# Reordered loads and key copies at the start of grouped attention, with function tables touched ahead and memory maxima taken by chunk

**Trace summary.** The page is one execution under the profiler, slowest core; times in us unless marked ns, Lnnn a source line. Parts: engine busy times, 40 slices in busy tenths (PEclk is TensorE's granted clock), DMA queues, the critical chain, the costliest instruction groups (busy, mean ns, idle before and its releaser), DMA issues. The chain is left out here.

```text
span 822.9 us, 12829 instructions; the slowest of 8 cores (814.4 to 822.9 us)
## 1 busy us (share of the span) xinstructions
PE 679.2 (83%) x4214; PEld 512.6 (62%) x4214; DVE 462.3 (56%) x1088; ACT 412.1 (50%) x792; POOL 311.5 (38%) x320
## 2 busy tenths in 40 slices
PE   4369999999986799378999859874789999999958
PEld 3247778777664577245555428643567777787646
DVE  3266876767852333568677322224646778777650
ACT  5146677766543156124656630122467666676532
POOL 5326676867610060420100000002437776767400
PEclk9589999999996899666999968997889999999988
DMA  7600111111102500152430010104411111111000
GB/s 166 216 22 21 42 41 32 31 31 33 41 1 102 198 18 1 52 65 29 47 39 9 1 42 11 54 40 129 116 30 32 31 32 41 42 31 41 11 1 14
DMA packets 21200, 39.81 MB, mean 48 GB/s; under 512 B 4752, under 2 KB 17040, under 8 KB 20368
## 3 DMA queue, kind: packets, MB, share of 16 engines
q1 hardware_dynamic: 21136, 38.99, 19.8%
HBM read 21.72 MB, written 0.26 MB: 27 GB/s over the span
## 5 line engine op out<-in xcount | busy, mean ns | idle before, releaser
L689 POOL TENSOR_TENSOR L_attn_sums<-L_attn_sums,L_attn_probs 128x512 f32<-128x512 f32 (+1 forms) x154 | 197.6, 1283 | 85.7 <-ACT L_attn_probs L1004 79.4
L1004 ACT ACTIVATE L_attn_probs<-L_attn_ps_s,bias 128x512 f32<-128x512 f32 (+1 forms) x208 | 139.8, 686 | 100.0 <-PE L_attn_ps_s L876 96.3
L875 PE MATMUL L_attn_ps_s<-L_attn_qx,L_attn_kx 128*128 128x256 f32 (+1 forms) x416 | 114.8, 301 | 10.4 <-ACT L_attn_probs L1004 5.8
L851 PE MATMUL L_attn_ps_x<-L_attn_kx,L_attn_qx 128*128 128x402 f32 x256 | 99.4, 398 | 21.1 <-issue 15.8
L876 PE MATMUL L_attn_ps_s<-L_attn_qo,L_attn_ko 128*128 128x256 f32 (+1 forms) x416 | 107.5, 283 | 0.0
L889 PE MATMUL L_attn_ps_u<-L_attn_probs,L_attn_v_sb 128*64 128x256 f32 (+1 forms) x832 | 100.5, 385 | 0.0
L875 PEld LDWEIGHTS L_attn_ps_s<-L_attn_qx,L_attn_kx 128*128 128x128 f32 (+1 forms) x416 | 77.6, 187 | 23.1 <-ACT L_attn_qo L993 8.0
L1090 DVE CUSTOM_DVE_ANT_0 Bw<-L_attn_ps_x,Bw 128x402 f32<-128x402 f32 x128 | 73.4, 573 | 28.3 <-PE L_attn_ps_x L851 25.1
L1090 DVE CUSTOM_DVE_ANT_0 L_attn_unread<-L_attn_ps_x,Bw 128x402 f32<-128x402 f32 x128 | 73.8, 576 | 24.2 <-PE L_attn_ps_x L851 20.9
L1080 DVE TENSOR_TENSOR L_attn_kx<-L_attn_ps_k,L_attn_ko 64x402 fp32r<-64x402 f32 x128 | 73.5, 574 | 21.1 <-ACT L_attn_ko L979 18.9
L851 PEld LDWEIGHTS L_attn_ps_x<-L_attn_kx,L_attn_qx 128*128 128x128 f32 x256 | 49.8, 198 | 46.3 <-issue 27.6
(11 more groups left out here) (287 smaller groups left out, 1196.6 us busy)
## 6 DMA issues: line engine op xcount, KB each, us to landing
L_attn_kx<-L_attn_ko SPq DMA_DIRECT2D x128, 100.5 KB, 2.2
W<-in_L_mlp_w SPq DMA_DIRECT2D x4, 1024.0 KB, 12.7
L_cross_kx<-A SPq DMA_DIRECT2D x32, 100.5 KB, 3.5
Bw<-in_L_w_wo SPq DMA_DIRECT2D x2, 1024.0 KB, 10.9
A<-in_L_w_wq SPq DMA_DIRECT2D x2, 896.0 KB, 11.1
A<-in_L_w_wk SPq DMA_DIRECT2D x2, 448.0 KB, 7.7
ctx_rows<-in_ctx SPq DMA_DIRECT2D x1, 832.0 KB, 7.4
ctxT<-in_ctxT SPq DMA_DIRECT2D x4, 201.0 KB, 4.7
```

What stands on the lines that cost most here:

```text
L689: eng.tensor_tensor(total, total, tile, ALU.add).then_inc(added_up, 1)
L851: pe.matmul(ps_x[n % 2][:, 0:w], qx[j % 2][:, at:at + P], kx[j % 2][h][:, c:c + w], start=True, stop=True).then_inc(rated, 1)
L875: pe.matmul(out, kx[j % 2][h][:, keys], qx[j % 2][:, cols], start=True, stop=False)
L1004: act.activation(probs[0:w, n % RING, :], ps_s[n % 2][0:w, :], ACT.Exp, bias=bias[0:w, k:k + 1]).then_inc(exped, 1)
```

**Old kernel.**

| | us |
|---|---|
| Time, median of 3 runs (lowest to highest) | 834.77 (830.31 to 843.47) |
| The profiled execution's own time | 824.7 |
| Its span on the slowest core | 822.9 |
| TensorE busy in it | 679.2 (83%) |
| VectorE busy | 462.3 (56%) |
| ScalarE busy | 412.1 (50%) |
| GpSimd busy | 311.5 (38%) |

**Reference program.**

```python
# L0 and L3, per batch element
q = layernorm(x) @ Wq * 64 ** -0.5
k, v = split(ctx @ Wkv)                      # 16 heads of 64, 1601 keys
attn = softmax(where(mask, q @ k.T, -inf))
x = x + tanh(attn_gate) * (attn @ v) @ Wo
x = x + tanh(ff_gate) * gelu(layernorm(x) @ W1) @ W2
# L1: rms norms, causal self attention with two experts' weights, cross attention over ctx, silu MLP
# L2
proj = ctx @ W_mem.T
mem = softmax(h @ proj.T / 16) @ proj
h = rmsnorm(h + sigmoid([h, mem] @ W_gate + b) * mem)
```

**Modification.** In the first layer each chunk of the context is loaded with the first pair's piece of a weight behind it, and the masks' and gates' loads follow. The rest of the q, k and v weights, the output weights and the expert masks' inputs are issued behind the first pair's key copies, and the MLP weights, in both layers, behind the second pair's. The second pair's queries and first chunk of keys are made in the first pair's rating. A one-element activation ("touch") is put where a later function's table can be loaded ahead. The memory stage takes maxima by chunk and joins them, and the second tile's scores wait by chunk.

```diff
+def touch(act, st, function):
+    act.activation(st.scratch[:, :], st.zero[:, :], function)
...
@@ memory_attention_phase
             def scores(b, par, qt):
-                pe.wait_ge(maxed, 2 * b + qt + 1)
-                for c, w in SCORE_CHUNKS:
-                    ins = pe.matmul(ps_s[:, c:c + w], ...)
-                ins.then_inc(scored, 1)
+                for i, (c, w) in enumerate(SCORE_CHUNKS):
+                    n = len(SCORE_CHUNKS) * (2 * b + qt) + i
+                    if n >= len(SCORE_CHUNKS):
+                        pe.wait_ge(chunk_maxed, n - len(SCORE_CHUNKS) + 1)
+                    pe.matmul(ps_s[:, c:c + w], ...).then_inc(scored, 1)
...
             def rowmax(b, qt):
-                dve.tensor_tensor_reduce(out=probs[qt][:, :], in0=ps_s[:, 0:S], ..., accum_out=negmax[:, qt:qt + 1]).then_inc(maxed, 1)
+                for i, (c, w) in enumerate(SCORE_CHUNKS):
+                    dve.wait_ge(scored, len(SCORE_CHUNKS) * (2 * b + qt) + i + 1)
+                    dve.tensor_tensor_reduce(out=probs[qt][:, c:c + w], ..., accum_out=parts[:, qt, i:i + 1]).then_inc(chunk_maxed, 1)
+                dve.wait_ge(chunk_maxed, len(SCORE_CHUNKS) * (2 * b + qt + 1))
+                dve.tensor_reduce(negmax[:, qt:qt + 1], parts[:, qt, :], AX_X, ALU.min).then_inc(maxed, 1)
...
@@ grouped_attention_phase, sync
             if first:
                 load_first(sp, st, io)
-                for chunk ...: ctxT chunk
-                rest = load_qkv_ahead(sp, st, io, n)
-            if first:
-                mask, mask_row
-                masks.load(sp)
-                load_qkv_rest(sp, rest)
-                load_wo_ahead(sp, st, io, n)
-            load_mlp_ahead(sp, st, io, n)
+                pieces, rest = qkv_pieces(st, io, n)
+                for chunk ...: ctxT chunk, then load_all(sp, pieces[chunk - 1:chunk] if chunk else [])
+                mask_row, mask, gates
             for j in range(NJ):
                 for chunk, (c, w) in enumerate(EVEN_CHUNKS):
                     sp.wait_ge(hi_ready, HG * (CHUNKS * j + chunk + 1))
                     for h in range(HG):
                         sp.dma_start(kx[j % 2][h]..., ko[j % 2][h]...).then_inc(k_repeated[chunk], 16)
+                if first and j == 0:
+                    load_all(sp, rest)
+                    load_wo_ahead(sp, st, io, n)
+                    masks.load(sp)
+                if j == 1:
+                    load_mlp_ahead(sp, st, io, n)
...
@@ tensor
                     if (chunk, h) in FIRST_V_AT:
                         make_v(0, FIRST_V_AT[chunk, h])
+                    if (chunk, h) == (2, 0):
+                        make_q(1)
+                    if (chunk, h) == (3, 1):
+                        make_k(1, 0)
...
-                if more:
+                if j and more:
                     make_q(j + 1)
...
-                    if more and k in K_AT:
+                    if more and k in K_AT and (j or k):
                         make_k(j + 1, K_AT[k])
...
@@ scalar
             if first:
-                act.wait_ge(st.gates_loaded, 16)
-                tanh of the gates
+                touch(act, st, ACT.Sqrt)
             norm.root(act)
+            if first:
+                ctx_high(0)
...
             copy_k(0, 3)
-            for part in range(1, V_PARTS):
+            take_v(0, 1)
+            if first: tanh of the gates
+            touch(act, st, ACT.Exp)
+            for part in range(2, V_PARTS):
                 take_v(0, part)
+            copy_q(1)
+            copy_k(1, 0)
             place_tops(0)
...
+            touch(act, st, ACT.Sqrt)
             take_u(NJ - 1)
```

More of the change, by code:

```diff
@@ L92, in load_first @@
     sp.dma_start(st.ident[:, :], io["ident"]).then_inc(st.ident_loaded, 16)
-    sp.dma_start(st.gates[:, 0, :], io["gates"].to_broadcast([P, 4])).then_inc(st.gates_loaded, 16)
 def load_mlp_ahead(sp, st, io, n):
@@ L148, in wait, with qkv_pieces @@
         self.eng.wait_ge(self.sem, self.count)
-def load_qkv_ahead(sp, st, io, n):
+def qkv_pieces(st, io, n):
     flat = st.A[:, :, :].rearrange("p a c -> p (a c)")
@@ L156, in load_qkv_ahead, with load_all @@
     to_k, to_v = flat[:, 8 * D:12 * D], flat[:, 12 * D:16 * D]
[L157 to L165, removed]
+    loaded, others = st.qkv_first[n], st.qkv_loaded[n]
+    first = [(to_k[:, 0:P], wk[:, 0:P], loaded["k"]), (to_v[:, 0:2 * P], wv[:, 0:2 * P], loaded["v"]),
+             (to_q[:, :, 0:P], wq[:, :, 0:P], loaded["q"])]
+    rest = [(to_k[:, P:], wk[:, P:], others), (to_v[:, 2 * P:], wv[:, 2 * P:], others), (to_q[:, :, P:], wq[:, :, P:], others)]
+    return first, rest
+def load_all(sp, pieces):
+    for to, source, loaded in pieces:
         sp.dma_start(to, source).then_inc(loaded, 16)
@@ L310, in memory_attention_phase @@
         negmax = ph.sb("negmax", [P, 2])
+        parts = ph.sb("parts", [P, 2, len(SCORE_CHUNKS)])
         rowsum = ph.sb("rowsum", [P, 2, 2])
@@ L339, in memory_attention_phase @@
         mem_ready = ph.sem("mem_ready")
+        chunk_maxed = ph.sem("chunk_maxed")
         norm = Norm(ph, st, "plain", ps_t)
@@ L364, in scores @@
                 pe.wait_ge(g_copied, b + 2)
-                pe.wait_ge(maxed, 2 * b + qt + 1)
-                for c, w in SCORE_CHUNKS:
-                    ins = pe.matmul(ps_s[:, c:c + w], g_sb[par][:, qt * P:(qt + 1) * P], ctxT[par][:, c:c + w],
-                                    start=True, stop=True)
-                ins.then_inc(scored, 1)
+                for i, (c, w) in enumerate(SCORE_CHUNKS):
+                    n = len(SCORE_CHUNKS) * (2 * b + qt) + i
+                    if n >= len(SCORE_CHUNKS):
+                        pe.wait_ge(chunk_maxed, n - len(SCORE_CHUNKS) + 1)
+                    pe.matmul(ps_s[:, c:c + w], g_sb[par][:, qt * P:(qt + 1) * P], ctxT[par][:, c:c + w],
+                              start=True, stop=True).then_inc(scored, 1)
             def make_g(b):
@@ L439, in rowmax @@
             def rowmax(b, qt):
-                dve.wait_ge(scored, 2 * b + qt + 1)
                 dve.wait_ge(turned, NG * (2 * b + qt + 1))
                 dve.sem_inc(dve_passed, 1)
-                dve.tensor_tensor_reduce(out=probs[qt][:, :], in0=ps_s[:, 0:S], in1=zeros[:, :], scale=-1.0, scalar=BIG,
-                                         op0=ALU.add, op1=ALU.min, accum_out=negmax[:, qt:qt + 1]).then_inc(maxed, 1)
+                for i, (c, w) in enumerate(SCORE_CHUNKS):
+                    n = len(SCORE_CHUNKS) * (2 * b + qt) + i
+                    dve.wait_ge(scored, n + 1)
+                    dve.tensor_tensor_reduce(out=probs[qt][:, c:c + w], in0=ps_s[:, c:c + w], in1=zeros[:, c:c + w], scale=-1.0,
+                                             scalar=BIG, op0=ALU.add, op1=ALU.min, accum_out=parts[:, qt, i:i + 1])\
+                        .then_inc(chunk_maxed, 1)
+                dve.wait_ge(chunk_maxed, len(SCORE_CHUNKS) * (2 * b + qt + 1))
+                dve.tensor_reduce(negmax[:, qt:qt + 1], parts[:, qt, :], AX_X, ALU.min).then_inc(maxed, 1)
             def copy_turned(b, qt, par):
@@ L530, in last @@
                 copy_u(B - 1)
+                touch(act, st, ACT.Sigmoid)
             drive(act, first, step, last)
@@ L693, in _ @@
             if first:
+                ctxT = io["ctxT"].rearrange("a c s -> (a c) s")
                 load_first(sp, st, io)
+                pieces, rest = qkv_pieces(st, io, n)
                 for chunk, (c, w) in enumerate(EVEN_CHUNKS):
-                    sp.dma_start(st.ctxT[:, c:c + w], io["ctxT"].rearrange("a c s -> (a c) s")[:, c:c + w])\
-                        .then_inc(st.ctx_loaded[chunk], 16)
-                rest = load_qkv_ahead(sp, st, io, n)
-            if first:
+                    sp.dma_start(st.ctxT[:, c:c + w], ctxT[:, c:c + w]).then_inc(st.ctx_loaded[chunk], 16)
+                    load_all(sp, pieces[chunk - 1:chunk] if chunk else [])
+                sp.dma_start(mask_row_in, io["mask_row"].to_broadcast([P, S_EVEN // 4])).then_inc(masks_loaded, 16)
                 sp.dma_start(mask_in[:, :], io["mask"]).then_inc(masks_loaded, 16)
-                sp.dma_start(mask_row_in, io["mask_row"].to_broadcast([P, S_EVEN // 4])).then_inc(masks_loaded, 16)
-                masks.load(sp)
-                load_qkv_rest(sp, rest)
-                load_wo_ahead(sp, st, io, n)
-            load_mlp_ahead(sp, st, io, n)
+                sp.dma_start(st.gates[:, 0, :], io["gates"].to_broadcast([P, 4])).then_inc(st.gates_loaded, 16)
             for j in range(NJ):
@@ L740, in _ @@
                 pool.memset(qo[i][:, :].bitcast(F32), 0.0).then_inc(zeros_ready, 1)
-            pool.wait_ge(st.qkv_first[n], 48)
+            pool.wait_ge(st.qkv_first[n]["k"], 16)
             split_wk(0)
@@ L749, in _ @@
                     if chunk == 1:
+                        pool.wait_ge(st.qkv_first[n]["q"], 16)
                         split_wq(0)
+                pool.wait_ge(st.qkv_first[n]["v"], 16)
```

(37 more changed lines are left out.)

**Estimate beforehand.** TensorE was taken to bound most of the kernel, with the change acting at the start and the joints between stages; 12.8 + 2 + 7.7 + 2 + 1.5 + 3 = 29 us off 834.77 gave 806 us, range 795 to 818.

**Outcome.** Change in run time: -3.4%.

| | before | after |
|---|---|---|
| Median of 4 runs (lowest to highest), us | 833.08 (830.31 to 843.47) | 809.36 (802.79 to 818.06) |
| Ratio after to before, 95% interval | | 0.9664 [0.9603, 0.9725] |
| Span of the profiled execution, slowest core, us | 822.9 | 804.9 |
| TensorE busy in it, us | 679.2 | 693.4 |

The change makes the kernel 3.4% faster, or 28 us of 833.08 by the ratio. The ratio leaves out the executions in which the cores of one die ran at a lower granted clock than the others, so it is not the ratio of the two medians. The page of the kernel after, in forty slices of 20.1 us: TensorE's matmul time, its granted clock, and the DMA engines' busy share.

A forecast was written before the change was run, and what follows sets the result against it.

The forecast's parts named there:

- the memory stage: Memory stage: maxima by chunk overlap the second tile's 2.16 us score wait and the 1.83 us second maximum, about 3 us.
- L3's key copies: Start of L3: its own first key copies stand behind two megabytes of weights, 1.5 us to win.
- the order of one queue: Kernel start: key copies issued ahead of some five megabytes of weights let the first rating start at about 21.3, winning 12.8 us.
- the head's 2 us: Head of the kernel: the square root's table and the earlier first context chunk bring it forward by about 2 us.
- The moved weights: L0 start: the second pair's weights, 1.7 megabytes issued at 21 us, should land by about 30 us, when needed.
- the strongest way to the other side: L0 rating: late weights stall the second pair's queries, about 10 us, and half the table loads are hidden: 820 us, within 2%.
- The joint behind the first rating: L0 and L3, before the first exponential: about 2.5 us each for table load and query copies, less 1.5 each, leaving 2.
- The tables: Norm roots and cross attention's first exponential: 1.28 us per load, six left besides the head's, 7.7 us.

**Why the prediction was right, and where its steps were not.**

The forecast was 806 us from a sum of 29 us; measured were 809.36 us, a ratio of 0.9664, and 30.2 us on undisturbed cores, those whose granted clock held no stretch at 0.81. The total is right, in part by luck: the wait for the moved weights, which was booked at nothing, cost about 4 us; the first pair's tiles, booked at nothing, gave back 6; and the memory stage and L3's key copies gave less than their terms.

**The main cause is the order of one queue.** It is the largest part of the gain, about 9 to 12 of the 30 us, with the function tables next. Before, the first pair's key copies were issued behind some five megabytes of weights; TensorE had finished its other work at 21 us and stood for 12.9 us until the first rating at 34.15 (9.5 to 15.0 over the eight cores, 12.0 on average). Copies first, the rating starts at 18.9 us on average instead of 33.8. Moving only the copies ahead in the old kernel made undisturbed cores 11.7 us faster (806.1 instead of 817.8); putting only the weights back ahead in the new kernel cost 8.6 us (796.1 instead of 787.5). Over all executions, by the cores with a mean granted clock of 0.91 or more, these are 12.5 and 9.6 us. This step of the forecast came out: 14.8 us were forecast for the first rating with the head's 2 us, and 14.9 measured; the copies' part of it was 11.8 us (33.8 to 22.0 with the copies alone moved), against 12.8 forecast from the one core whose rows were read, and the rest is the head's.

**The moved weights had no slack.** The forecast said that 1.7 megabytes issued at 21 us should land in time for the second pair's queries at about 30. They landed about then: GpSimd got them at 29.7 to 31.4 us. What was wrong is the time at which they are needed. TensorE had nothing else from 26.1 to 28.6 us on, and GpSimd's split of the weights stood between the landing and TensorE, so that TensorE waited 3.3 to 5.3 us with the rating stopped. The last piece took 8.3 to 9.1 us to land, and 8.0 to 10.0 with the output weights moved out of its way. This was the strongest way to the other side that the forecast named; the stall came, at about 4 us and not the 10 that were feared. It also fits that the copies' order is worth 8.6 us in the new kernel and 11.7 in the old: there nobody asks for these weights before 34 us.

**The joint behind the first rating was sized from the wrong thing.** The forecast counted 2.5 us for a table load and the query copies, less 1.5 us of work moved into the rating, in each layer. In L0 the rating's stretch grew by 3.8 us, mostly that wait, and the first pair's tiles shrank by 6.1, from 31.5 to 25.4 us. The 6.1 was not in the sum: with the queries made behind the rating, VectorE came to the expert masks' position arithmetic only when GpSimd had begun its additions, its three instructions took 3.7 us instead of 1.0, and TensorE waited 4.2 us for them. With the queries put back the pair took 31.6 us again and the rating 15.7 instead of 21.7. The two cancel: the second pair's first exponential came 0.6 us later, and that kernel's undisturbed cores took 786.0 us against 787.5 in the profiled execution, 788.4 against 786.7 over all, which is too near to tell. The queries' move is worth something where the weights are there: with the weights ahead of the copies the rating and the pair took 41.2 us together, with both parts as changed 47.1, and before 49.4. The 8.2 us from 49.4 to 41.2, with a table's load among them, are well above the 1 us that was booked for this layer. The Trainium skill ("SBUF — State Buffer", section "Who interferes with whom") says that a VectorE instruction with two SBUF inputs, or in a two-port mode, contends with a GpSimd instruction that reads SBUF, and that the loser blocks. By that rule, the rows agree: 0.43 us became 1.50 for the one with two inputs.

**The tables came out at their size.** The forecast counted seven loads of 1.28 us that ScalarE ran with nothing else to do, 9.0 us, one of them in the head and six booked by themselves as 7.7, and one more in each layer's first exponential. Without any touch the undisturbed cores of the profiled execution took 7.8 us longer, the head's 1.5 among it, and those of all executions 9.0; six of the seven stretches that end at a root or at cross attention's first exponential grew by 1.0 to 1.9 us. At each of the six roots the load stood between VectorE's last instruction and ScalarE's, with 1.44 us from the one to the other instead of 0.16 at cross attention's. The loads at the first exponentials bring nothing by themselves once the queries are made earlier: in L3 that stretch was 16.4 us without the touches and 16.3 with them. The Trainium skill ("ScalarE: Activation LUTs", section "What ACT_TABLE_LOAD costs") adds a drain of about 1.38 us to each load, 2.66 us in all. The rows differ: at cross attention's root the load cost an idle ScalarE 1.28 us and nothing more.

**L3's key copies gave nothing.** The forecast booked 1.5 us for them, since they stand behind two megabytes of weights. But TensorE came to L3's first rating without a pause in the kernel before (core 5; the matmul before it is the last of the values):

```profile
577.38 0.28 PE L837 MATMUL L_attn_ps_m<-L_attn_wv_hi,ctx_lo 128*128 128x256 f32 x1
577.50 0.53 PE L851 MATMUL L_attn_ps_x<-L_attn_kx,L_attn_qx 128*128 128x402 f32 x2
```

From the norm's root to that rating it was 10.1 us before and 10.0 after. The 3.6 us that L3's start did win lie behind the first rating: 0.7 up to the first exponential and 2.9 in the first pair, where 1 us was booked.

**The memory stage was half right.** Maxima by chunk let the second tile's scores start without waiting for the whole first maximum, and the second maximum ended with its scores. The forecast took 3 us from these two waits. The stage is 1.7 us shorter: the second exponential also waits behind ScalarE's copies of the first tile's transposes, which the sum left out. From the first exponential to the second the maxima over the row took 5.4 us where TensorE's granted clock stayed at 1.0 and 7.1 where it fell to 0.5 for the second tile's scores; by chunk it was 4.3 on every core.

**The whole chip's time gives less than the undisturbed cores.** The slowest core of the profiled execution took 804.9 us and two others 787 and 788; TensorE's granted clock was 0.81 for 118 us on the former and never on the latter. The forecast had no term for this.

**What to carry to other kernels.**

In a queue that keeps its order, sort by when each transfer is first needed, small hand-overs between engines ahead of megabytes for later stages; and then look who asks next for what was moved back, and count its landing from a row of the same size, since a wait can reopen one step on. Work moved out of a joint is worth what the engine behind it waits for, and on VectorE that depended here on what GpSimd did beside it. Before a term is booked for an overlap, follow the next engine's own order past it. And read a part of 1 to 3 us from the stretch around it: the end of the program, from two cores, was off by as much.

**What the runs showed of the hardware.**

- Beside the two levels of TensorE's clock, some cores were granted 0.81 for some 110 to 160 us of an execution: in the changed kernel cores 0 to 3 from about 250 to 427 us, and 6 and 7 from about 530 to 689. It comes in pairs of cores and not always in the same place: with the queries put back it was cores 4 and 5 from 88 to 250 us and 2 and 3 from 333 to 494, and 6 and 7 for 12 to 15 us near the end; with the weights put ahead of the key copies none. In the changed kernel such cores took 8 to 17 us more than the 787.5 of the others. The kernel before had none of it in its profile, but in another session its single times ranged from 833.54 to 897.21 us, the longest two with one die at a mean granted clock of 0.76 to 0.78. The Trainium skill ("TensorE: Matmul & The Clock Gate", section "Seeing it yourself") tells of a current limiter that grants 13/16 of the clock to a whole die; the level agrees with the rows, the whole die doesn't always: in the changed kernel it was cores 6 and 7 of a die with 4 and 5 free. What sets it off was not tried, and so it stays open whether the change makes it likelier.
- VectorE on 128x256 elements: 0.29 us alone and 0.99 or 1.24 us beside GpSimd's additions for one input, 0.43 and 1.50 us for two.
- A table load ahead of a root made 1.44 us of the 0.16 us between VectorE's last instruction and the root of cross attention; the load itself took 1.28 us.
- Eight matmuls of the memory scores took 2.98 us at a granted clock of 1.0 and 4.68 us where it was 0.5 for 3.4 us of them.
- 0.9 megabytes issued as the last of 1.73 took 8.3 to 9.1 us from issue to landing with 1 megabyte behind it, and 8.0 to 10.0 without.
